# Moving the end of a recurrence and two groups of transposes to earlier places in a software-pipelined block

### What does this kernel compute?

```python
x = x + tanh(g_xattn[0]) * attention(layernorm(x), ctx, ctx, wq, wk, wv, wo)      # stage A
x = x + tanh(g_ffn[0])   * dense(layernorm(x), w1, w3, w2)                         # stage A
x = x + tanh(g_xattn[1]) * wkv(w, u, k=layernorm(x), v=ctx)                        # stage W
x = x + tanh(g_ffn[1])   * mixture(layernorm(x), router, shared, experts)          # stage M

def step(carry, kv_t):            # wkv, one position
    p, q, o = carry
    kt, vt = kv_t
    no = maximum(o, u + kt)
    A, E = exp(o - no), exp(u + kt - no)
    y = (A * p + E * vt) / (A * q + E)
    no2 = maximum(w + o, kt)
    A2, E2 = exp(w + o - no2), exp(kt - no2)
    return (A2 * p + E2 * vt, A2 * q + E2, no2), y
```

### What does the change do?

In turns 2 to 7 VectorE computes the recurrence's second half (`add_to_sum`, `divide`, `add_to_values`, `quotient`) around the softmax's maximum instead of in pieces up to the first dense chunk. TensorE transposes the recurrence's output (`y_T`) behind the up product of mixture chunk 6 instead of behind dense chunk 1, and the normalised rows z3 (`z_T`) behind that of dense chunk 0 instead of dense chunk 4. The addition to the rows, its statistics, the normalisation on ScalarE, the row factors on GpSimd and the high and low parts of z3 move along. Turn 1 (`second`), `closing` and `last` keep their order.

```diff
@@ -30,12 +30,14 @@
 TRANSIT = [
     ("A", "ctxT0"), ("A", "ctxT1"), ("M", "combT"), ("W", "z2T0"), ("W", "z2T1"), ("A", "z0T0"), ("A", "z0T1"),
     ("A", "q0"), ("A", "q1"), ("A", "k0"), ("A", "k1"), ("A", "u0"), ("A", "u1"), ("A", "v0"), ("A", "v1"),
-    ("A", "scores"), ("A", "pT"), ("A", "wo0"), ("A", "wo1"), ("A", "z1T0"), ("A", "z1T1"), ("W", "yT0"), ("W", "yT1"),
+    ("A", "scores"), ("A", "pT"), ("A", "wo0"), ("A", "wo1"), ("W", "yT0"), ("W", "yT1"), ("A", "z1T0"), ("A", "z1T1"),
     ("W", "z3T0"), ("W", "z3T1"), ("W", "route"), ("W", "logits"),
 ]
 
 SECOND = [("A", "ctxT0"), ("A", "ctxT1"), ("A", "z0T0"), ("A", "z0T1"), ("A", "q0"), ("A", "q1"), ("A", "k0"), ("A", "k1"),
-          ("A", "u0"), ("A", "u1"), ("W", "z2T0"), ("W", "z2T1"), ("A", "v0"), ("A", "v1")] + TRANSIT[TRANSIT.index(("A", "scores")):]
+          ("A", "u0"), ("A", "u1"), ("W", "z2T0"), ("W", "z2T1"), ("A", "v0"), ("A", "v1"),
+          ("A", "scores"), ("A", "pT"), ("A", "wo0"), ("A", "wo1"), ("A", "z1T0"), ("A", "z1T1"), ("W", "yT0"), ("W", "yT1"),
+          ("W", "z3T0"), ("W", "z3T1"), ("W", "route"), ("W", "logits")]
 
 CHUNKS = [("M", c) for c in range(10)] + [("A", c) for c in range(6)]
 
@@ -748,6 +750,8 @@
                     keep_clock(3)
                 attend(t)
                 m_up(6)
+                if w:
+                    y_T(t)
                 m_up(7)
                 m_down(5)
                 m_up(8)
@@ -760,18 +764,16 @@
                 if first:
                     keep_clock(6)
                 f_up(0)
+                if w:
+                    z_T(t, "W", "z3T", zw_row, 2)
                 m_down(8)
                 f_up(1)
-                if w:
-                    y_T(t)
                 m_down(9)
                 f_up(2)
                 if first:
                     context_T(t1)
                 f_up(3)
                 f_up(4)
-                if w:
-                    z_T(t, "W", "z3T", zw_row, 2)
                 f_up(5)
                 if first:
                     z_T(t1, "A", "z0T", za_row, 1)
@@ -1064,6 +1066,8 @@
                 m_chunk(7)
                 m_chunk(8)
                 high_parts(t, "A", "z1T", za_h, za_h_set)
+                if w:
+                    normalise(t, "W", 2, x2, zw_row, rstd_w, shift_w)
                 if first:
                     high("gate")
                 m_chunk(9)
@@ -1073,19 +1077,17 @@
                     act.wait_ge(tern_set, 3)
                 f_chunk(0)
                 f_chunk(1)
+                if w:
+                    high_parts(t, "W", "z3T", zm_h, zm_h_set)
                 if first:
                     high("up")
                 f_chunk(2)
                 if first:
                     context_T(t1)
                 f_chunk(3)
-                if w:
-                    normalise(t, "W", 2, x2, zw_row, rstd_w, shift_w)
                 f_chunk(4)
                 if first:
                     normalise(t1, "A", 1, attention_rows(t1), za_row, rstd_a, shift_a)
-                if w:
-                    high_parts(t, "W", "z3T", zm_h, zm_h_set)
                 high_hidden(t, ("A", HC - 2))
                 squash(t, ("A", HC - 1))
                 if w:
@@ -1250,6 +1252,8 @@
                 row_factors(t, "A", 2, mv_a, nmean_a, var_a, rstd_a, shift_a)
                 m_weigh(6)
                 m_low(6)
+                if w:
+                    row_factors(t, "W", 2, mv_w, nmean_w, var_w, rstd_w, shift_w)
                 m_weigh(7)
                 m_low(7)
                 m_weigh(8)
@@ -1257,8 +1261,6 @@
                 m_weigh(9)
                 m_low(9)
                 for c in range(HC - 1):
-                    if w and c == 2:
-                        row_factors(t, "W", 2, mv_w, nmean_w, var_w, rstd_w, shift_w)
                     if t.fixed and t.i == 0 and c == 3:
                         row_factors(Turn(1, NB, True), "A", 1, mv_a, nmean_a, var_a, rstd_a, shift_a)
                     low_hidden(t, ("A", c))
@@ -1579,59 +1581,55 @@
                     scan_values(t, 1)
                     divide(t, 0, 0)
                     divide(t, 0, 1)
+                    add_to_sum(t, 1)
+                    divide(t, 1, 0)
+                    divide(t, 1, 1)
                 if first:
                     ternary_scales()
                     ternary_weights(0, 1)
                 row_max(t)
+                if w:
+                    add_to_values(t, 1)
+                    quotient(t, 0)
+                    quotient(t, 1)
                 m_gate(5)
                 row_scale(t)
                 if first:
                     gate_gains()
                     ternary_weights(2)
-                if w:
-                    quotient(t, 0)
                 add_attention(t)
                 wait_taken(dve, t, "A", "wo0", "wo1")
                 statistics(t, "A", 2, xa, bn_a, mv_a)
                 m_gate(6)
+                if w:
+                    add_recurrence(t)
+                    wait_taken(dve, t, "W", "yT0", "yT1")
+                    statistics(t, "W", 2, x2, bn_w, mv_w)
                 if first:
                     dve.wait_ge(shift_done["A"], t.count("A", 2, 2))
                     fade_rows()
                 m_gate(7)
-                if w:
-                    add_to_sum(t, 1)
-                    divide(t, 1, 0)
                 m_gate(8)
                 low_parts(t, "A", "z1T", za_h, za_l, za_h_set, KH, 2 * KH)
                 if first:
                     low("down")
-                if w:
-                    add_to_values(t, 1)
                 m_gate(9)
-                if w:
-                    divide(t, 1, 1)
-                    quotient(t, 1)
                 gate(t, ("A", 0))
-                if w:
-                    add_recurrence(t)
+                gate(t, ("A", 1))
+                if w:
+                    low_parts(t, "W", "z3T", zm_h, zm_l, zm_h_set, 0, KH)
                 if m:
                     add_sums(t, "M", gain_m[:, 0:1], x3, out_row)
-                gate(t, ("A", 1))
                 if first:
                     low("gate")
                     gate(t, ("A", 2))
                     dve.wait_ge(x_in, t1.count("A", 16, 16))
                     statistics(t1, "A", 1, attention_rows(t1), bn_a, mv_a)
-                if w:
-                    wait_taken(dve, t, "W", "yT0", "yT1")
-                    statistics(t, "W", 2, x2, bn_w, mv_w)
                 for c in range(3 if first else 2, HC - 1):
                     gate(t, ("A", c))
                 if first:
                     low("up")
                     scan_slots()
-                if w:
-                    low_parts(t, "W", "z3T", zm_h, zm_l, zm_h_set, 0, KH)
                 gate(t, ("A", HC - 1))
                 low_tail(t)
                 if first:
```

More of the change, by code:

```diff
@@ L1607, in turn @@
                     low("down")
+                m_gate(9)
+                gate(t, ("A", 0))
+                gate(t, ("A", 1))
                 if w:
-                    add_to_values(t, 1)
-                m_gate(9)
-                if w:
-                    divide(t, 1, 1)
-                    quotient(t, 1)
-                gate(t, ("A", 0))
-                if w:
-                    add_recurrence(t)
+                    low_parts(t, "W", "z3T", zm_h, zm_l, zm_h_set, 0, KH)
                 if m:
                     add_sums(t, "M", gain_m[:, 0:1], x3, out_row)
-                gate(t, ("A", 1))
                 if first:
```

### Where does the old version spend its time?

The page is one execution under the profiler, slowest core; times in us unless marked ns, Lnnn a source line. Parts: engine busy times, 40 slices in busy tenths (PEclk is TensorE's granted clock), DMA queues, the critical chain, the costliest instruction groups (busy, mean ns, idle before and its releaser), DMA issues.

```text
span 733.7 us, 13037 instructions
## 1 busy us (share of the span) xinstructions
PE 699.6 (95%) x4548; PEld 597.3 (81%) x4548; DVE 526.0 (72%) x983; ACT 372.6 (51%) x710; POOL 354.3 (48%) x362
## 2 busy tenths in 40 slices
PE   7898889999999999999999999999999999998996
PEld 6786777788878888888878888888878888787785
DVE  3878397785777678885787678886777668798432
ACT  5557524654467535754457544754457544623331
POOL 3005303473537355473637455472646455285354
PEclk9999999999999999999999999999999999999999
DMA  8141000110112011110012011110012010021111
GB/s 292 34 125 56 1 29 1 60 44 15 29 59 88 14 44 59 57 46 14 29 57 86 15 43 57 44 57 14 29 57 79 22 38 34 14 60 44 59 63 52
DMA packets 31875, 37.04 MB, mean 50 GB/s; under 512 B 2958, under 2 KB 23140, under 8 KB 31844
## 3 DMA queue, kind: packets, MB, share of 16 engines
q1 hardware_dynamic: 31844, 36.63, 15.9%
HBM read 32.30 MB, written 4.33 MB: 50 GB/s over the span
## 4 chain that ended last, share of the span: by engine, by line
PE 69%; DVE 7%; POOL 4%; issue 3%; ACT 1%; POOLq 0%; DVEq 0%; ACTq 0%
PE gate_ps L504 18%; PE sums L504 17%; PE up_ps L504 16%; PE transit L504 9%; PE transit L496 3%; POOL hid_l L1211 2%; POOL act_sb L1220 2%; PE transit L593 2%; PE transit L613 2%; PE transit L637 1%; DVE wk L1498 1%; DVE act_sb L1463 1%; ACT hid_h L994 1%; DVE act_sb L1465 1%; PE transit L624 1%
## 5 line engine op out<-in xcount | busy, mean ns | idle before, releaser
L1211 POOL TENSOR_TENSOR hid_l<-act_sb,hid_h 128x512 fp32r<-128x512 f32 x120 | 163.9, 1365 | 182.5 <-ACT hid_h L994 182.5
L1463 DVE SCALAR_TENSOR_TENSOR act_sb<-act_sb,gate_ps 128x512 f32<-128x512 f32 (+1 forms) x128 | 86.6, 677 | 110.6 <-ACT act_sb L976 110.6
L994 ACT ACTIVATE hid_h<-act_sb 128x512 fp32r<-128x512 f32 (+1 forms) x128 | 80.5, 629 | 99.8 <-POOL act_sb L1220 80.7
L1220 POOL TENSOR_TENSOR act_sb<-act_sb,late 128x512 f32<-128x512 f32 x64 | 94.8, 1481 | 56.2 <-DVE act_sb L1465 53.5
L504 PE MATMUL sums<-down_h,hid_h 128*128 128x256 f32 x320 | 91.4, 286 | 3.8 <-POOL hid_l L1211 3.8
L504 PE MATMUL sums<-down_h,hid_l 128*128 128x256 f32 x320 | 90.2, 282 | 0.0
L504 PE MATMUL sums<-down_l,hid_h 128*128 128x256 f32 x320 | 90.2, 282 | 0.0
L1465 DVE TENSOR_TENSOR act_sb<-act_sb,up_ps 128x512 f32<-128x512 f32 x120 | 82.4, 687 | 4.1
L976 ACT ACTIVATE act_sb<-gate_ps 128x512 f32<-128x512 f32 x80 | 47.3, 591 | 72.5 <-PE up_ps L504 61.2
L504 PEld LDWEIGHTS sums<-down_h,hid_h 128*128 128x128 f32 x320 | 60.6, 189 | 8.4 <-issue 5.5
L504 PEld LDWEIGHTS sums<-down_l,hid_h 128*128 128x128 f32 x320 | 60.8, 190 | 2.0
(11 more groups left out here) (209 smaller groups left out, 1714.0 us busy)
## 6 DMA issues: line engine op xcount, KB each, us to landing
late<-combine_rows SPq DMA_DIRECT2D x64, 256.0 KB, 3.1
ctx_tok<-in_ctx SPq DMA_DIRECT2D x8, 512.0 KB, 4.0
xa<-in_x SPq DMA_DIRECT2D x7, 512.0 KB, 3.4
out_x<-late SPq DMA_DIRECT2D x7, 512.0 KB, 3.2
wk<-in_L_ffn_w SPq DMA_DIRECT2D x2, 682.0 KB
late<-in_L_ffn_w_down SPq DMA_DIRECT2D x1, 1024.0 KB, 7.0
wk<-in_L_ffn_w_gate SPq DMA_DIRECT2D x2, 512.0 KB, 4.6
wk<-in_L_ffn_w_up SPq DMA_DIRECT2D x2, 512.0 KB, 4.8
```

The lines of the kernel that those rows point to most:

```text
L994: nc.scalar.activation(hid_h[0:n, pos], act_sb[0:n, pos], ACT.Copy).then_inc(hid_h_set, 1)
L1211: nc.gpsimd.tensor_tensor(hid_l[:, pos], act_sb[:, pos], hid_h[:, pos].bitcast(F32), ALU.subtract).then_inc(hid_l_set, 1)
L1220: nc.gpsimd.tensor_tensor(act_sb[:, pos], act_sb[:, pos], comb_sb[:, pos], ALU.mult).then_inc(weighted, 1)
L1463: nc.vector.scalar_tensor_tensor(mine, mine, 1.0, gate_ps[pos][0:hidden_rows(chunk)], ALU.add, ALU.mult).then_inc(gated_one, 1)
```

### How long did it take before?

| | |
|---|---|
| time, median of 3 (lowest, highest) | 734.9 us (733.43, 735.0) |
| the profiled execution: time, span | 735.49 us, 733.7 us |
| TensorE (PE) busy | 699.6 us, 95% |
| TensorE weight loads (PEld, beside PE) | 597.3 us, 81% |
| VectorE (DVE) busy | 526.0 us, 72% |
| ScalarE (ACT) busy | 372.6 us, 51% |
| GpSimd (POOL) busy | 354.3 us, 48% |
| mean granted TensorE clock | 0.995 |

### What was predicted before the run?

The prediction took TensorE to bound the kernel and a new wait for the sums banks to decide: +1.8 us a turn, times 6 = +11 us, so 746 us, range 739.5 to 750.5, slower by over 0.2% with 0.82.

### What happened to the run time?

The edit cost 1.3% of the run time.

| | before | after |
|---|---|---|
| time, median of 6 | 734.79 us (732.98 to 735.96) | 743.5 us (743.25 to 746.08) |
| ratio to before, 95% interval | | 1.0131 (1.0111 to 1.0151) |
| profiled execution's span | 733.7 us | 741.5 us |
| TensorE busy, 300 to 382 us | 81.41 us | 79.56 us |
| mean turn, turns 4 to 7 | 82.94 us | 84.54 us |

The account below looks back on a forecast made before the run.

Parts of the forecast that it names:

- TensorE bounds the changed stretch: From 300 to 382 us TensorE is busy 81.41 of 82 us, so moving work off other engines can win little.
- The first dense down product waits for the addition: Addition of the mixture's sums ends 5.1 us after the second dense up product, TensorE arrives at 3.3: about 1.8 us idle.
- Taking z3's transposes from the last dense chunks: Last dense chunks: frees 0.87 us of TensorE work, but chunk 3's hidden values come no earlier; little is won back.
- The stretch from the second dense up product to the last dense down product: Dense chunks: this span stays near 17.5 us, while 1.74 us of transposes now stand ahead of it.
- +1.8 us a turn, times 6 = +11 us: Whole kernel: the wait of 1.8 us in each of six changed turns adds 11 us, giving 746 us.
- The other side: Addition hidden after all, emptier VectorE and ScalarE shorten the dense chain 0.4 us a turn: near 732.5 us; faster given 0.11.

### Why was the prediction right, and by how much it was off?

The main cause of the measured 743.5 us against 734.79: VectorE's addition of the mixture's sums was put behind dense gate 1 and the low parts of z3, and TensorE, which needs the banks that it reads, stood still for 1.54 us in each of six turns (9.3 us). With that one order put back the time was 738.3 us and a turn 1.12 us shorter. The second cause is the new place of the z3 part (its row factors, normalisation, transposes, high and low parts): with that back in the last dense chunks too, a turn was another 0.54 us shorter and the kernel took 734.8 us, the time of the kernel before. What is left of the change, the recurrence finished and transposed earlier, is worth 0.06 us a turn in its trace (82.88 against 82.94 us). The parts were put back one after the other, so 1.12 + 0.54 − 0.06 gives the whole 1.60 us a turn by construction; in another order the single prices may differ. The low parts of z3 alone make up the first cause: with the addition behind gate 1 but ahead of them, TensorE waited 0.35 us a turn and the turn was 1.15 us shorter than in the changed kernel.

Point by point:

- *TensorE bounds the changed stretch, so moving other engines' work wins little.* Right. VectorE's 4.16 us gap ahead of the softmax's maximum was filled to 0.20 us, and the turn did not get shorter for it: with only that part left the gap is 0.24 us and the time 734.8 us.
- *The first dense down product waits for the addition, some 1.8 us a turn.* The mechanism was right in each link: gate, low parts, addition, in that order and back to back. The size was 1.54 us; the term that was too large was the time to the addition's end, put at 5.1 us behind the second dense up product, which came out near 4.85 (367.27, the start of the last mixture down product, to 372.12). Its four operations alone had been put at 4.84 us, the tanh's 0.75 without a row (it took 0.69); the 0.26 us of gaps on top did not come out, in the net. TensorE reached its wait 3.45 us behind that up product instead of 3.3, and started 0.14 us after the addition's end, which nearly cancel. By the Trainium skill, page "PSUM — Partial Sum Buffer", section "Engine vs sequencer instructions", the queues of ScalarE, VectorE and GpSimd are strict FIFO. The trace agrees: the sums were complete by 368.85 us and VectorE began to read them at 370.72, as the low parts ended.
- *Taking z3's transposes from the last dense chunks frees work but the gap opens.* Right. A wait of 0.67 us for chunk 3's low part appeared in every turn, and the run with the z3 part put back priced the move at 0.54 us a turn. Most of that is the difference of the two places: 0.79 us of transposes ahead of a mixture down product, where TensorE is full, against 0.32 us in the last dense chunks. There the transposes lie inside the wait for the low part, and the 0.32 us come from z3's normalisation, which delays chunk 4's tanh on ScalarE; the forecast had no term for that.
- *The stretch from the second dense up product to the last dense down product stays near 17.5 us, with 1.74 us of transposes moved ahead of it.* Right in the number: 17.64 us before (364.06 to 381.70), 17.52 (367.27 to 384.79) after. The two groups of transposes that left it take 0.79 us each to the next product, 1.58 and not 1.74. The two waits, 1.54 and 0.67, come to more than that; what kept the stretch from growing the forecast did not name, and its net number was in part luck: the wait lets gate 1 catch up, and pauses of 0.1 to 0.3 us around the dense products go, 0.8 us a turn in all (the largest, from the dense up product 3 to the down product behind it: 2.13 us before, 1.86 after). These pauses coming back, and the wait for chunk 3's low part growing from 0.67 to 0.87 us, are why undoing a wait of 1.54 us gave only 1.12; the pauses are also why putting the addition behind the gate in the kernel before made a wait of 0.85 us and a turn only 0.34 us longer.
- *+1.8 us a turn, times 6 = +11 us, 746 us.* A turn, measured from one to the next of VectorE's last dense remainder, grew by 1.60, six turns by 9.5 us (from 497.60 to 507.14 us between that operation at the end of turn 1 and at the end of turn 7). The profiled spans differ by less, 7.8 us, because the first two turns, whose code is the same, took 1.7 us less in the execution after. There TensorE's granted clock differed, as the windows of 30 to 60 us show, before and after (columns as in the page's windows: length, busy time by engine, clock):

```profile
30.00:60.00 30.00, 26.54 (x196) 22.61 (x192) 23.10 (x37) 18.02 (x33) 3.32 (x6) 0.94 0.43 123
```

```profile
30.00:60.00 30.00, 25.81 (x188) 21.76 (x184) 23.76 (x40) 17.71 (x31) 4.62 (x6) 1.00 0.43 123
```

  1.00 is the upper level, 2.4 GHz, throughout; a mean of 0.94 has a part at the lower one, 1.2 GHz. TensorE was busy for 24.94 and 25.08 of the first 30 us, so nearly alike. That the clock made the 1.7 us is not shown by a run of its own. The forecast's sum had no term for this; its range covered it.
- *The other side: the addition is hidden after all, 732.5 us.* It did not occur. The kernel with the addition's order put back still had the z3 part's cost, so even then it would have been above the kernel before.

What stays open: whether the recurrence's earlier end is worth 0.06 us a turn or nothing; the interval of that run, 0.998 to 1.0017, holds both. Moving only z3's transposes, or only its normalisation, was not tried; nor was finishing the recurrence earlier with the z3 part untouched and the addition behind the gate.

### What carries over to other kernels?

When work moves earlier in an engine's queue, look at what it now stands in front of: here two operations of 0.6 us each, of no hurry themselves, stood in front of the one that frees an accumulator, and taking them out of its way gave 1.15 us in every turn. A wait that TensorE shows is not what its removal gives, since the wait also covers shorter pauses behind it, which no view of waits lists; compare the length of a whole turn, marked by one unchanged instruction. And look at where TensorE would be waiting anyway: transposes of 0.80 us lay hidden in such a wait, and cost their whole 0.79 us where TensorE is full. What moves with them on another engine counts too: in the same place z3's normalisation held up ScalarE's next tanh, and with it the chain that TensorE waits for, by 0.32 us.

### What did the runs show of the hardware?

VectorE's scan over 520 columns took two lengths with the same operands' shapes. VectorE's timeline in the kernel before:

```profile
318.24 2.22 DVE L1478 TENSOR_TENSOR_SCAN wk<-fades,wk 128x520 f32<-128x520 f32 x1
...
327.16 1.23 DVE L1482 TENSOR_TENSOR_SCAN wk<-fades,wk 128x520 f32<-128x520 f32 x1
```

GpSimd's timeline in the same stretch; it is idle from 326.69 us on, and so beside the scan at 327.16:

```profile
318.17 1.20 POOL L1198 TENSOR_TENSOR wk<-wk,vw 128x512 f32<-128x512 f32 x1
319.32 2.23 POOL L1211 TENSOR_TENSOR hid_l<-act_sb,hid_h 128x512 fp32r<-128x512 f32 x1
...
324.95 1.74 POOL L1220 TENSOR_TENSOR act_sb<-act_sb,late 128x512 f32<-128x512 f32 x1
```

The slow scan began 0.07 us behind a GpSimd operation and ended 1.09 us after that one did, and the GpSimd operation that came next took 2.23 us instead of 1.29. By the Trainium skill, page "SBUF — State Buffer", section "Who interferes with whom", a VectorE instruction with two SBUF inputs contends with a GpSimd instruction that reads SBUF, for a pair of ports that is held as an exclusive lock. These rows agree, as these operations of both engines have their inputs in SBUF: each seems to have waited for the other in turn. The chain of waits from 312 to 332 us holds only TensorE's work, so none of it was on the path that set the turn's length.
